# SyncE's load order in a long convolution with routed matrix products: filter stores between heads 13 and 16, weight pieces in quarters among the heads

### Which function is being tuned?

```python
K = 2.0 * einsum('hn,hnl->hl', Ct, exp(dtA[:, :, None] * arange(L))).real      # (64, 1024)
y = irfft(rfft(x, n=2*L) * rfft(K, n=2*L)[None], n=2*L)[..., :L] + x * D[:, None]
x = x + y * (arange(L)[None, :] < length[:, None])[:, None, :]                 # (128, 64, 1024)
x = x + einsum('bsi,boi->bso', x, weight[adapter_ids])                         # weight (16, 1024, 1024)
```

### Which lines change?

SyncE's order of issue alone is changed. The filter stores of groups 1, 2 and 3 come one each after the loads of heads 13, 14 and 15, where all three stood between heads 14 and 15. The last piece of the first weight is fetched in quarters of 256 KB, one after each of heads 16 to 19, where it went whole ahead of head 15. The second weight is fetched with heads 24 to 55, one quarter for two heads, where it went with heads 32 to 47, one for each.

```diff
+NEXT_WEIGHT = 6
...
-                load_heads(first_its - 1, 0, 3)
+                load_heads(first_its - 1, 0, 1)
                 for g in range(1, GROUPS):
+                    s = g - 0
+                    load_heads(first_its - 1, s, s + 1)
                     store_filters(g)
-
-                load_piece(0, PIECES - 1)
-                load_heads(first_its - 1, 3, UNROLL)
                 for g in range(1, GROUPS):
 
                     sp.wait_ge(k_stored[g], 16)
-                with sp.Fori(first_its, 2 * first_its) as it:
+                for s in range(UNROLL):
+                    load_heads(first_its, s, s + 1)
+                    load_quarter(0, PIECES - 1, s)
+                with sp.Fori(first_its + 1, NEXT_WEIGHT) as it:
                     load_heads(it)
                 for k in range(PIECES):
 
                     sp.wait_ge(raw_used, k + 1)
-                    for s in range(UNROLL):
-                        load_heads(2 * first_its + k, s, s + 1)
-                        load_quarter(1, k, s)
-                with sp.Fori(2 * first_its + PIECES, H // UNROLL) as it:
+                    for q in range(4):
+                        it, s = NEXT_WEIGHT + 2 * k + q // 2, q % 2 * 2
+                        load_heads(it, s, s + 1)
+                        load_quarter(1, k, q)
+                        load_heads(it, s + 1, s + 2)
+                with sp.Fori(NEXT_WEIGHT + 2 * PIECES, H // UNROLL) as it:
                     load_heads(it)
```

### What does the profiler show before the change?

One profiled execution on the slowest core, in us unless ns is written; L12 is line 12 of the kernel. 1 busy time (PEld: TensorE's weight loads), 2 busy tenths in 40 slices (PEclk: granted clock), 3 DMA queues, 4 the chain that ended last, 5 costly groups with the idle time before them and its releaser, 6 DMA issues.

```text
span 1276.1 us, 22957 instructions
## 1 busy us (share of the span) xinstructions
PE 1193.6 (94%) x6284; PEld 1049.3 (82%) x6285; DVE 806.5 (63%) x676; ACT 282.5 (22%) x288; POOL 198.6 (16%) x103
## 2 busy tenths in 40 slices
PE   0899799998999996999999999999998999999996
PEld 0789799998999995888888888888887887888884
DVE  7686377864676554987636766543639829918930
ACT  2343233222232221111111111111111111111110
POOL 2400000000000001221222222222221222221320
PEclk9999899999999997999999999999999999999998
DMA  6366767688987774987757777664747847756431
GB/s 169 116 217 221 230 211 250 227 263 251 265 266 234 231 237 135 260 219 193 197 132 189 196 186 188 158 167 110 181 130 195 208 121 184 197 135 166 117 75 44
DMA packets 154809, 238.36 MB, mean 187 GB/s; under 512 B 14098, under 2 KB 112530, under 8 KB 154770
## 3 DMA queue, kind: packets, MB, share of 16 engines
q1 hardware_dynamic: 90866, 134.60, 40.4%
q10 hardware_dynamic: 63904, 103.31, 27.1%
HBM read 170.46 MB, written 70.03 MB: 188 GB/s over the span
## 4 chain that ended last, share of the span: by engine, by line
PE 82%; DMA 7%; DVE 5%; issue 3%; POOL 1%; ACT 1%; SPq 0%; DVEq 0%; ACTq 0%; POOLq 0%
PE prod_ps L1075 56%; PE prod_ps L993 22%; PE turned_ps L966 4%; DMA x_dram<-x_in 3%; DMA x_in<-in_x_dram 3%; DVE wt L825 1%; DVE wt L821 1%; DVE turned L816 1%; POOL big L369 0%; ACT t_split L428 0%; POOL big L368 0%; POOL big L367 0%; DVE x_in L796 0%; PE turned_ps L959 0%; DVE raw L814 0%
## 5 line engine op out<-in xcount | busy, mean ns | idle before, releaser
L1075 PE MATMUL prod_ps<-wt,u_split 128*128 x3312 | 754.7, 390 | 18.0 <-ACT u_split L487 11.7
L1075 PEld LDWEIGHTS prod_ps<-wt,u_split 128*128 128x128 f32 x3312 | 624.0, 188 | 148.4 <-issue 18.9
L993 PE MATMUL prod_ps<-t_split,u_split 128*128 128x400 f32 (+7 forms) x2304 | 378.6, 321 | 0.6 <-DVE u_split L788 0.4
L993 PEld LDWEIGHTS prod_ps<-t_split,u_split 128*128 128x128 f32 x2304 | 365.0, 191 | 10.8 <-issue 0.8
L375 POOL TENSOR_TENSOR u_split<-plain,u_split 128x1024 fp32r<-128x1024 f32 x69 | 176.6, 2559 | 1010.8 <-ACT u_split L487 1010.8
L883 DVE STREAM_TRANSPOSE plain<-xn 128x1024 f32<-128x1024 f32 x69 | 84.9, 1231 | 190.8 <-POOL u_split L375 184.5
L494 ACT COPY res<-prod_ps 128x1024 f32<-128x1024 f32 x69 | 70.0, 1015 | 605.6 <-PE prod_ps L1075 605.6
L825 DVE TENSOR_TENSOR wt<-turned,wt 128x2048 f32 (+1 forms) x64 | 167.3, 2613 | 9.0 <-DVE wt L821 9.0
L796 DVE COPY_PREDICATED x_in<-reach,prod_ps 128x912 f32<-128x912 int32 x64 | 78.8, 1231 | 138.3 <-PE prod_ps L993 137.7
L816 DVE STREAM_TRANSPOSE turned<-raw 128x2048 f32<-128x2048 f32 x64 | 148.0, 2312 | 2.2
L428 ACT CAST t_split<-strip 128x1024 fp32r<-128x1024 f32 x64 | 67.1, 1048 | 292.1 <-PE prod_ps L993 275.6
(11 more groups left out here) (157 smaller groups left out, 111.2 us busy)
## 6 DMA issues: line engine op xcount, KB each, us to landing
raw<-in_L_cond_weight_dram SPq DMA_DIRECT2D x256, 256.0 KB, 5.3
xn<-x_dram ACTq DMA_DIRECT2D x138, 256.0 KB, 3.6
out_dram<-res ACTq DMA_DIRECT2D x138, 256.0 KB
x_in<-in_x_dram SPq DMA_DIRECT2D x64, 512.0 KB, 4.4
strip<-kpad_dram SPq DMA_DIRECT2D x64, 512.0 KB, 5.0
x_dram<-x_in ACTq DMA_DIRECT2D x64, 512.0 KB, 4.8
kpad_dram<-kmat SPq DMA_DIRECT2D x4, 64.0 KB, 2.6
c_sb<-in_L_cond_C_dram SPq DMA_DIRECT2D x1, 32.0 KB, 2.1
```

Of the source, the lines that this page charges most:

```text
L993: ins = T.matmul(acc[:, lo:hi], u[:, lhs, m, :], t[:, rhs, lo - P * m:hi - P * m], start=(m == 0 and (lhs, rhs) == (0, 0)), stop=last, ski ...
L1075: ins = T.matmul(prod_ps[:, s, HALF * half:HALF * half + HALF], u_split[s][:, lhs, c, :], wt[:, bass.ds(at_buf + at_w, HALF)], start=(c == ...
```

### How long did it take before?

| what | before |
|---|---|
| time, median of 3 runs | 1279.5 us (1276.26 to 1284.0) |
| the profiled execution's own time | 1277.81 us |
| its span | 1276.1 us |
| TensorE matmul busy | 1193.6 us (94%) |
| VectorE busy | 806.5 us (63%) |
| ScalarE busy | 282.5 us (22%) |
| GpSimd busy | 198.6 us (16%) |
| read and written in DRAM | 170.46 MB and 70.03 MB |
| mean granted TensorE clock | 0.985 |

### What did the forecast say?

The prediction took TensorE to bound the filter stage, resting only for SyncE's late loads. Gross 7.1 + 2.3 + 7.0 + 1.7 = 18 us, less 4 kept back, gave net 14 us and a forecast of 1266 us, range 1260 to 1274.

### Did it help?

Faster: a run takes 0.61% less time than it did.

Over 12 runs of each, the changed kernel took 1269.37 us (median, 1262.75 to 1275.46) and the kernel before 1276.13 us (1271.81 to 1284.0; nine new runs beside the three from which the 1279.5 us came). The ratio is 0.9939, 95% interval 0.9917 to 0.996: 0.6% faster, 6.8 us between the medians, inside the range given, about half of the 14 us that the sum promised.

The account below looks back on a forecast made before the run.

Parts of the forecast that it names:

- the range given: Whole kernel: 1260 to 1274 us around the forecast of 1266 us; faster by over 0.5% was given a chance of 0.82.
- the 14 us that the sum promised: Whole kernel: net gain of 14 us, from 18 us gross (7.1 + 2.3 + 7.0 + 1.7) less 4 kept back.
- the filter stage is bound by TensorE, which rests only for late loads: Filter stage: TensorE is the limit at about 6.5 us a head, resting only where SyncE's loads come late.
- head 15's rows would land in time: Head 15: rows should land by 145, before they are needed at 146.6, which removes 7.1 us.
- the slow clock would go with the pause: Head 15: if the slow clock follows from the pause, a further 0.9 + 1.4 us go.
- heads 16 to 19, now dense with weight quarters, cost something: Heads 16 to 19: the quarters make them dense, one of the reasons for keeping back 4 us.
- the second term: Mostly 285 to 340 us: 7.0 us of pauses and about 1.7 us of slow clock go with one quarter for two heads.
- 4 us were kept back: Taken off the gross 18 us: head 16 waits for the last store, heads 16 to 19 dense, some pauses among heads 24 to 55.
- a head's traffic of 1.5 MB leaves no pause: Later heads: one quarter for two heads takes a head's traffic from 1.8 to 1.65 MB; at 1.5 MB no pause showed.
- The strongest way to a loss: Late last store, heads 16 to 19 pause 2 us each, later pauses only move: near 1286 us; slower by over 0.5% 0.04.
- the forecast of 1266 us: Whole kernel: time forecast after a net gain of 14 us, range 1260 to 1274 us.

### Why the gain is half of what was predicted

The largest part of the gain comes from the first half of the change: head 15's strip and rows no longer stand behind three filter stores and a 1 MB weight piece. In the kernel before TensorE waited 7.1 us there and then ran 2.3 us slower; in the changed one it did not wait for head 15. With that half alone the kernel took 1273.07 us against 1278.56 us (ratio 0.9962, 0.9935 to 0.999). In four traces with this order heads 12 to 20 took 54.12 to 58.85 us, against 62.94 us before and 62.55 us with the other half of the change alone, where pauses of 1.74 and 5.42 us stood at heads 14 and 15. The whole change took 1268.44 us beside those runs, 4.6 us less than its first half alone, so spreading the second weight gave something too, though the intervals against the kernel before overlap (0.9899 to 0.996 with the whole change).

Most of the 8.4 us over which the three stores were issued was itself a wait. Rows of the kernel before, 130 to 146 us (total us, times, longest us):

```profile
SPq L275 <- DVE kmat L713: 7.3, 2, 6.2
```

SyncE stood there for filters that VectorE had not finished, and head 15's loads stood behind that wait and the weight piece after it; its rows then took 8.4 us from their issue at 145.32 us to the start of its transposes at 153.73 us.

- That the filter stage is bound by TensorE, which rests only for late loads, held: with 256 KB less a head to load, heads 20 to 63 took 280.65 us without one pause, 6.53 us a head.
- That head 15's rows would land in time held, and that the slow clock would go with the pause held too: its transposes took 1.09 us, where they had taken 1.97 us.
- That heads 16 to 19, now dense with weight quarters, cost something held in kind: 0.34 us at head 16 and 1.38 us at head 17 in one trace, 2.41 us at head 17 in the other. Of the 9.4 us that pause and slow clock had cost at head 15, 7.4 and 6.8 us were gained, 8.8 us in the trace of the first half alone, and 4.1 us with the second weight cut to one eighth, where heads 16 and 17 waited 0.81 and 2.59 us though their order was the same. How much these heads cost differs from run to run.
- The step that failed is the size of the second term: 7.0 us of later pauses and 1.7 us of slow clock, which spreading the second weight was to remove but for a small rest (4 us were kept back for this and the costs at heads 16 to 19 together). Heads 20 to 63 took 290.07 us before and 286.99 and 286.23 us in two traces after, 3.1 and 3.8 us gained of 8.7. The pauses came back at heads 34 and 50 in one trace, at 46, 54, 57, 60 and 63 in the other. Spreading alone gave nothing in its trace (290.54 us, in one of its slowest runs) and a ratio of 0.9968 (0.994 to 0.9996) in the timed runs, 3.8 us between the medians. It is worth a few us, about half of what was counted on, and how many stays uncertain.
- The reason under it was the reading that a head's traffic of 1.5 MB leaves no pause. The trace before did not show that. Its last weight quarter went out at 367.02 us, and TensorE still waited 0.54 us at head 50 and 0.71 us at head 53:

```profile
367.02 0.43 SPq L231 DMA_DIRECT2D raw<-in_L_cond_weight_dram  x1
...
392.87 1.09 PE L966 MATMUL turned_ps<-ident,x_in 128*128 128x128 f32 x8 [0.54 <-DMA x_in<-in_x_dram]
...
413.31 1.09 PE L966 MATMUL turned_ps<-ident,x_in 128*128 128x128 f32 x8 [0.71 <-DMA x_in<-in_x_dram]
```

- The runs show the same: with the second weight cut to one eighth, pauses of 1.63 and 1.29 us stood at heads 57 and 61, where no weight is loaded at all. Rows can only be loaded once the result of four heads before is stored; in the changed kernel a store landed after 5.0 us as the median, but 7.9 and 8.6 us passed from the store to the load that waits for it ahead of the pauses at heads 34 and 17, and while SyncE waits for it the next strip waits too. The spread traffic still reaches that point: 1.65 MB a head left pauses, 1.5 MB a few, and about 1.4 MB (a quarter for two heads, and half of the rows or strips left out) none in the two traces that have it.
- The strongest way to a loss, pauses of 2 us at each of heads 16 to 19, did not happen: in the worst of the traces two of them waited, 3.4 us together.
- The sum left out one thing. The second stage took 773.5 us in the trace before and 777.5 us after, though nothing of it changed. A second trace of the changed kernel showed 775.3 us and the others 773.5 to 777.6 us, so this is most likely how long the slow clock (1.2 of 2.4 GHz) happens to last behind the same three pauses.
- That the forecast of 1266 us came within 3.4 us of the measured 1269.37 us is in part luck of the starting point. It was 14 us under 1279.5 us, the median of three runs; over twelve runs the kernel before took 1276.13 us, 3.4 us less. The same 14 us taken from there would have given 1262.1 us, 7.2 us from the measured time. The gain was 6.8 us, half of the one forecast.

In the traces the stretch between heads 12 and 63 is 10.5 and 10.7 us shorter, the timed medians are 6.8 and 10.1 us apart (ratios 0.9939 and 0.993). These agree within their intervals. Whether the trace before happened to show more pauses than the kernel usually has was not tried with a second trace of it; the first half alone, which loads the second weight as before, took 288.96 us for heads 20 to 63 against its 290.07 us.

### What carries over to other kernels?

When one in-order queue issues all loads, look for a late consumer's load behind a bulk transfer with no hurry, and put the bulk behind it in small parts. Such a pause is large enough to be read from one trace: here it was 7.1 and 5.4 us in the two traces with the old order, and gone in the six with the new one. Do not count all of the small scattered pauses near full DMA share as removable by spreading the same bytes. Where they were looked at here (heads 17, 34 and 57) a store had taken 7.5 to 8.6 us to release its buffer, so ask how much slack each reused buffer has against the slowest store in the trace, not the median one. Before a rule such as "no pause at this traffic" goes into a sum, hold it against every wait of the trace. Read the same stretch in two traces of one kernel before a term of 1 to 4 us goes into a sum.

### What did the runs show of the hardware?

- A 512 KB store landed in 3.5 us (median) where the DMA engines moved 217 GB/s in all, in 3.9 us at 241 GB/s and in 5.0 us at 251 GB/s. For single ones 7.5 to 8.6 us passed before the load that waited for them was issued.
- The same 3.25 us pause of TensorE was followed by a granted clock of 1.00 in one trace and 0.66 in the next 5 us of another; the second stage, with the same instructions and three such pauses (11.6, 3.2 and 3.2 us), was 773.5 to 777.6 us long.
- DMA engines near full share and near idle lay 5 us apart (1.03 at 260 us, 0.08 at 265 us), while the mean from 180 to 455 us was 0.80: the mean share hid both the full stretches and the time lost behind SyncE's wait.
